# Leaving out the short TensorE fills between the score units of a fused transformer block

## The edit

The seven fills that stand in the entries of units 1, 3, 5, 12, 21, 37 and 53 are left out; the seven fills ahead of unit 0 stay. A step on the same bank that comes later then waits itself for the bank's last user.

```diff
-    (1, "warm.5>6"),
     (2, "peak.2 w_inverse.1 load_kv.1 peak.3 a_norm_act.4"),
-    (3, "warm.20>6"),
     (4, "scale_k_dve.3 peak.4 w_add_up.0 peak.5 high.3"),
-    (5, "warm.14>6"),
...
-    (12, "low.2 weigh.0.1.0 bias_kv.4 warm.18>0 peak.11 store_parts.2"),
+    (12, "low.2 weigh.0.1.0 bias_kv.4 peak.11 store_parts.2"),
...
-    (21, "warm.16>7 w_add_up.2 low.4 store_sums.0 peak.21"),
+    (21, "w_add_up.2 low.4 store_sums.0 peak.21"),
...
-    (37, "peak.36 warm.19>6 store_sums.1 peak.37 w_quant_dve.3"),
+    (37, "peak.36 store_sums.1 peak.37 w_quant_dve.3"),
...
-    (53, "x_inverse.0 warm.8>7 x_norm.0 peak.53 x_mask_grid.0"),
+    (53, "x_inverse.0 x_norm.0 peak.53 x_mask_grid.0"),
```

## What the kernel has to compute

```python
h = jnp.concatenate([tok(x), txt], axis=1)                 # 549 x 256
# attention, on layernorm(h); 16 heads of 16 channels
q, k, v = (lin(h_norm).reshape(b, 16, 16, t) for lin in ...)
attn = jnp.einsum('bhdt,bhds->bhts', k, v) * temperature   # 549 x 549 per head
attn = jax.nn.softmax(attn, axis=-1)
h = h + jnp.einsum('bhdt,bhts->bhds', q, attn).reshape(b, t, d)
# feed-forward, on layernorm(h)
gate, y = fp4_linear(x, w_gate), fp4_linear(x, w_up)       # 256 -> 704
h = h + fp4_linear(silu(gate) * y, w_down)
```

## Where the time went without the edit

| what | before |
|---|---|
| time, median of 3 runs | 166.67 us (166.44 to 166.76) |
| profiled execution, its own time | 166.15 us |
| span of the slowest core, core 5 | 164.3 us |
| spans of the 8 cores | 162.3 to 164.3 us |
| mean granted TensorE clock, cores 0 to 7 | 0.966, 0.979, 0.969, 0.969, 0.979, 0.990, 0.978, 0.969 |
| busy on core 5: TensorE, VectorE, ScalarE, GpSimd | 144.0, 128.9, 90.6, 72.5 us |
| matmuls of the fills (L956), all of them | 112, mean 282 ns, 15.3 us busy |

### Profiler output for the unedited kernel

How to read it: one execution, slowest core, us unless ns; L and a number is a source line. 1 busy time by engine, 2 the same in 40 slices (tenths; PEclk the granted TensorE clock), 3 DMA queues, 4 the chain that set the end, 5 groups by cost and what they waited for, 6 DMA issues and landing times.

```text
span 164.3 us, 3025 instructions; the slowest of 8 cores (162.3 to 164.3 us)
## 1 busy us (share of the span) xinstructions
PE 144.0 (88%) x922; PEld 77.0 (47%) x922; DVE 128.9 (78%) x272; ACT 90.6 (55%) x223; POOL 72.5 (44%) x133
## 2 busy tenths in 40 slices
PE   6879999789599578898987796989999999999993
PEld 6656663564243232244223332544444665557771
DVE  1364857979379997899999989999799789976951
ACT  3061420478449578798889876867852472130220
POOL 5526060506958351314042553245956268646100
PEclk9999999999999996999999999999999999999999
DMA  4994367586884634371300231010000100000111
GB/s 83 197 295 170 97 136 209 126 120 120 252 231 116 119 86 133 76 135 37 110 4 2 67 72 34 2 44 23 0 0 0 45 4 0 0 18 2 34 56 33
DMA packets 14287, 13.53 MB, mean 82 GB/s; under 512 B 2765, under 2 KB 12606, under 8 KB 14271
## 3 DMA queue, kind: packets, MB, share of 16 engines
q1 hardware_dynamic: 14271, 13.34, 33.5%
HBM read 9.96 MB, written 3.37 MB: 81 GB/s over the span
## 4 chain that ended last, share of the span: by engine, by line
PE 42%; DVE 17%; SPq 15%; DMA 11%; issue 11%; ACT 2%; POOL 0%; DVEq 0%; POOLq 0%; ACTq 0%
PE ps L1093 15%; PE ps L1120 9%; PE ps L1067 8%; SPq L636 6%; DVE neg_max L1226 6%; PE ps L1054 5%; DMA wqkv<-wqkv_dram 5%; SPq L631 4%; DMA v_stack<-split_scratch 4%; DMA split_scratch<-kv_parts 2%; DVE w_scaled L1164 2%; PE ps L1105 2%; DVE neg_max L1234 2%; DVE w_steps L1168 2%; ACT probs L866 1%
## 5 line engine op out<-in xcount | busy, mean ns | idle before, releaser
L866 ACT ACTIVATE probs<-ps,neg_max 128x549 f32<-128x549 f32 x72 | 51.4, 718 | 27.9 <-DVE neg_max L1226 23.2
L1226 DVE TENSOR_REDUCE neg_max<-ps 128x1 f32<-128x549 f32 x62 | 43.3, 716 | 5.1 <-PE ps L1054 4.4
L1054 PE MATMUL ps<-v_stack,k_stack 96*128 96x37 bf16 (+3 forms) x160 | 28.5, 291 | 11.4 <-ACT probs L866 7.8
L1067 PE MATMUL ps<-probs,q_scaled 128*32 128x293 f32 (+3 forms) x320 | 31.4, 415 | 1.3 <-POOL q_scaled L721 0.9
L1093 PE MATMUL ps<-w_gate_up_t,c_quantised_t 128*128 128x320 f32 (+7 forms) x80 | 26.5, 468 | 0.4 <-ACT c_quantised_t L886 0.3
L1054 PEld LDWEIGHTS ps<-v_stack,k_stack 96*128 96x128 bf16 (+1 forms) x160 | 9.8, 101 | 33.6 <-ACT probs L866 18.3
L721 POOL TENSOR_TENSOR q_scaled<-q_t,z_inv 128x64 f32<-128x64 f32 (+1 forms) x20 | 6.3, 318 | 26.6 <-issue 11.1
L1093 PEld LDWEIGHTS ps<-w_gate_up_t,c_quantised_t 128*128 128x128 f32 (+3 forms) x80 | 12.9, 175 | 9.7 <-issue 3.4
L988 PE MATMUL ps<-wqkv,a_normed_t 128*112 128x512 f32 (+5 forms) x40 | 14.9, 499 | 1.4 <-DMA wqkv<-wqkv_dram 0.9
L956 PE MATMUL ps<-ident 128*128 128x128 f32 x112 | 15.3, 282 | 0.2 <-ACT sums L875 0.2
L1067 PEld LDWEIGHTS ps<-probs,q_scaled 128*32 128x32 f32 (+1 forms) x320 | 9.0, 108 | 13.8 <-issue 7.7
(11 more groups left out here) (102 smaller groups left out, 219.4 us busy)
## 6 DMA issues: line engine op xcount, KB each, us to landing
w_raw<-w_rows_dram SPq DMA_DIRECT2D x4, 352.0 KB, 6.1
k_stack<-split_scratch SPq DMA_DIRECT2D x18, 68.6 KB, 3.3
v_stack<-split_scratch SPq DMA_DIRECT2D x18, 68.6 KB, 3.4
split_scratch<-kv_parts SPq DMA_DIRECT2D x3, 336.0 KB, 4.5
tok_w_t<-tok_wt_dram SPq DMA_DIRECT2D x1, 768.0 KB, 8.4
w_raw<-down_rows_dram SPq DMA_DIRECT2D x2, 352.0 KB, 5.1
attn_scratch<-sums SPq DMA_DIRECT2D x16, 34.3 KB, 1.7
wqkv<-wqkv_dram SPq DMA_DIRECT2D x1, 512.0 KB, 8.1
```

Source lines behind the costliest of these rows:

```text
L866: act.activation(pt[:, n, :], ps[:, 2 * BANK * slot_of[g]:2 * BANK * slot_of[g] + T], ACT.Exp, bias=negmax[:, qi % 2, j:j + 1], accum_out= ...
L1054: mm = pe.matmul(bank(2 * slot, rows, s0, s1, base), kstack[:, s, j, t0:t0 + rows], vstack[:, s, j, s0:s1], start=True, stop=True)
L1067: mm = pe.matmul(ps[32 * j:32 * j + 32, SUMS + s0:SUMS + s1], qs[lo:lo + k, s, c, j, :], pt[lo:lo + k, n, s0:s1], start=(c == 0), stop=(c ...
L1226: dve.tensor_reduce(negmax[:, s, j:j + 1], ps[:, 2 * BANK * slot:2 * BANK * slot + T], AX_X, ALU.max, negate=True).then_inc(max_done, 1)
```

## On the chip

Change in run time: +1.9%.

| kernel | time, median | kernel before on the same chip | ratio, 95% interval |
|---|---|---|---|
| the change, first measurement | 170.69 us (169.26 to 172.5) | 166.71 us | 1.0186 (1.0098 to 1.0275) |
| the change, second measurement | 169.59 us (169.17 to 172.09) | 167.27 us | 1.0148 (1.0102 to 1.0194) |

The change makes the kernel slower by 1.5 to 1.9%. There the cores span 164.2 to 167.4 us (before 162.3 to 164.3) at mean granted clocks of 0.918 to 0.939 (before 0.966 to 0.990).

What follows compares the result with a forecast made beforehand. It took loads and exponentials to bound the first quarter, VectorE's maxima and quantising steps to lead from 48 us, and not TensorE for most of the way. Sum: 166.67 - 0.3 + 1.0, about 167.4 us, range 165.9 to 169.2.

Steps and rivals of the forecast that it cites:

- one more fall, or longer ones: Without fills, 29 to 38 us becomes thin and 58, 75 and 91 us thinner; TensorE's clock falls more, charged 1.0 us.
- the price of these falls, 1.0 us in all: Charge for TensorE's clock falling once more or for longer, with part hidden under the load ending at 43.8 us.
- the extra fall at 29 to 38 us: Without its fills this stretch becomes about as thin as 55 to 60 us, where the clock falls to 0.50 soon after.
- the gaps at 75 and 91 us: Places where TensorE's work becomes thinner without fills, as at 58 us; no separate cost was given.
- one fall at about 1.5 us: At 62 to 66 us in the kernel before, half clock was said to lose VectorE, the leading engine, about 1.5 us.
- part would hide under a load: Part of the falls' cost hides under the v_stack load ending at 43.8 us, so 1.0 us is charged in all.
- a gain of 0.3 us for the fill at 47.73 us: Only this fill, 1.09 us, lies on the chain; with VectorE busy for all of 47 to 49 us, 0.3 us counts.
- way to the other side: No further clock fall comes, scores start earlier after 47.73 and 75 us, ending at 166.1 us; chance of faster 0.25.

## Looking back

### Why the prediction had the direction and missed the size

The main cause of the measured slowdown: without the fills of units 37 and 53 TensorE falls to half its clock at 76 to 82 us and at 92 to 98 us, where VectorE, busy for 1.92 of 2.00 us at 78 to 80 us in the kernel before, has no slack for late scores. The stretch of VectorE's work over the first of these grows from 8.81 to 9.90 us on the mean of the eight cores, the one over the second from 2.94 to 4.68 us, 2.8 us together. Putting these two fills back brings the kernel from 1.48% above before to 0.45%; putting the five others back leaves it at 1.51%.

- The forecast that fewer fills would make TensorE's clock fall again was right: one more fall, or longer ones, stood in it, and the trace of the changed kernel shows three new places, at 30 to 42 us on 8 of 8 cores, at 76 to 86 us on 6, at 90 to 98 us on 8. Keeping the waits and leaving out only the products gave 170.19 us, so it is the work of the fills that holds the clock.
- The step that failed is the price of these falls, 1.0 us in all. The forecast looked for the extra fall at 29 to 38 us and named the gaps at 75 and 91 us only as "thinner". It priced one fall at about 1.5 us, which was good for the one at 76 to 82 us (1.4 to 1.5 us on the six cores that have it) and low for the one at 92 to 98 us (1.3 to 2.6 us, 1.74 us on the mean of all eight). Then it charged less than one, since part would hide under a load. The fall that hides is the early one: on the pair of cores compared, TensorE's wait for that load shrank from 2.25 to 0.78 us and the scores behind it came 0.12 us later by themselves. The two that don't hide were not counted: 2.8 us on the mean of the cores.
- The forecast counted a gain of 0.3 us for the fill at 47.73 us, which stood on the chain of waits. It did not show, but it was not tried by itself: the kernel with this fill and the other four of the first five put back took 169.69 us, the one without any 169.59 us.
- The forecast's way to the other side, an end at 166.1 us because no further fall would come, did not happen.

The Trainium skill, page "TensorE: Matmul & The Clock Gate", Part 1 on the HAM clock gate, states that half clock is the default, that activity releases it, and that the two states are 1.2 and 2.4 GHz. The windows here agree: with the late fills in place a window of their stretches reads 1.00, without them 0.50, and the windows between (0.72, 0.66) hold a change of level.

What stays open: with the two late fills back the kernel is still 0.45% above before (0.02 to 0.88%). The fall at 30 to 42 us is still there, and the one that before has too, at 56 to 64 us, lasts longer on some cores; which of them makes this rest was not tried, and the five other fills by themselves gave nothing measurable back. In the one trace of this kernel the rest lies ahead of 72 us: there VectorE is 0.97 us late on the mean of the eight cores, and later steps lose nothing more. On the slowest core a step that stood at 17.4 us starts at 20.9 us, ahead of the places of all seven fills.

### What to carry to other kernels

A matmul whose result nobody reads can be worth its time: two fills of 1.1 us, placed where TensorE waits for another engine, saved about 1.0% of this kernel by keeping the clock for the work behind them. Before taking such work out, go through every place where it stands and ask which engine leads in the few microseconds after it: a fall under a load wait cost 0.1 us on the cores compared here, one in a stretch led by VectorE 1.3 to 2.6 us. Price the falls one by one, for each place, instead of charging a sum.

### What the runs showed of the hardware

- The clock fell with no long pause of TensorE: ahead of the fall at 94 us its single waits were 1.05, 0.96, 0.30 and 0.31 us, with scores of 0.39 us between them.
- Half clock didn't double every group. Eight weighing matmuls went from 0.70 to 1.21 us (1.73 times) and a unit's two score matmuls from 0.41 to 0.64 us (1.56 times).
- Falls come and go by core in one execution of one program: in the second profile of the changed kernel six cores fell at 76 to 82 us and two did not, while all eight fell at 90 to 98 us. A fill did not hold the clock on every core either: with the one of unit 53 in place, one core of the kernel before fell at 88 to 93 us, and two of the kernel with this fill alone put back at 89 to 94 us.
